# A six-phase transformer kernel: table constants in one load, 512-wide second products in four banks, last transposed scores over six banks, a joint 48-row FFN tile

## The chip, the cores and the metric

One core of a Trainium2 chip. The time is the device time of one execution in microseconds (us), the median of several runs. TensorE (PE) does the matrix products into PSUM, a memory of eight banks of 512 float32 columns per partition. VectorE (DVE), ScalarE (ACT) and GpSimd (POOL) work on 128 partitions; SyncE (SP) only issues transfers here. ScalarE and GpSimd issue transfers too. GpSimd does not read PSUM in this kernel.

## The reference

Four sequences of 512 tokens, width 256, float32. Six residual stages, each behind a layer norm without weights:

```
x = x + 0.5 * ffn0(ln(x))     # gate, up: 256 -> 688, silu(gate) * up, down: 688 -> 256
x = x + attn0(ln(x))          # 16 heads of 16, alibi bias, causal
x = x + 0.5 * ffn0(ln(x))
x = x + 0.5 * moe(ln(x))      # u + 2 shared experts + 16 routed experts of 176, top 4 by sigmoid
x = x + attn1(ln(x))          # rope, 16 query heads, 4 key/value heads, causal
x = x + 0.5 * moe(ln(x))
```

The FFN's three weights are not given as numbers: each element is an index of 0 to 15 into a table `lut` of 16 values, `w = lut[idx]`.

## The kernel before, in words

A phase is a block of its own, with a barrier of all engines at its end: the table stage (`ffn_weights`), then `ffn`, `attn0`, `ffn`, `moe`, `attn1`, `moe`. Within a block each engine has its own program, and semaphores tie them together. X, all 2048 tokens, stays in SBUF. FFN and expert phases run over the four batches, one batch a step, with e counting steps over all phases.

**Precision by three passes.** Each float32 operand is split into a rounded upper part and the rest. ScalarE writes the upper part (a copy into the rounded type fp32r), GpSimd or VectorE the difference. `three_passes` (L203) forms hi x hi, lo x hi and hi x lo into one bank; the first operand of `matmul` after the output is the stationary one, the second the moving one.

**The table stage.** Weights are built by TensorE. VectorE makes masks `idx == k` (L377), two values of k at a time on the two halves of the partitions; ScalarE (L426) and VectorE (L365) make diagonals with the upper and lower parts of the table's values in `DHL`; a product of diagonal and mask (L405), summed over eight pairs, gives upper and lower parts of the weight, which ScalarE and at the last unit VectorE evict (L431, L340). The columns are cut into eight units; SyncE loads their indices by two transfers a unit (L351). ScalarE's program begins with five small transfers for constants (two of the identity, two of the table, one of the values of k), one of the 128-wide identity, and four of X (L265); then it waits for the constants and starts on the diagonals. VectorE's program does the first unit's masks and differences alternately, and in between, after unit 2, the layer-norm statistics of batch 0, for which all of X must be there, and after units 3 and 5 more of layer norm. MASKS has room for 12 masks.

**FFN step.** The hidden width 688 is cut into five tiles of 128 and one of 48 rows. `up(m)`: six products of 512 for gate in bank 2 + m % 2 and six for up in bank 4 + m % 2. ScalarE applies silu (L489), VectorE multiplies with up (L516), ScalarE rounds (L498), GpSimd takes the difference (L531), and two tiles later (LAG = 2) `down(m)` adds the second products in banks 6 and 7. Two tiles remain at the end; the transposes for the next batch's layer norm (L179, banks 0 and 1) stand before them, and their upper and lower parts XH (L184) and XL (L188) are what the next step waits for.

**Second products.** `down_product` (L214) holds four token tiles as two to a bank, banks 6 and 7. Since two sums share a bank, `down_open` (L209) first writes zeros over both banks by two products of a zero tile (L212), and no other product of the step has the start flag. Stationary is the hidden tile of 128 tokens, moving are 256 columns of the weight, upper or lower part. `epilogue_add_dve` (L279) adds a half of each bank to X (L283). In an expert step VectorE does it at the start of the next step, elsewhere at the end.

**Expert step.** 25 tiles: 3 of the shared experts first, then 22 routed. First products in bank 2 + k % 4, relu with bias (L658) into the ring HR of four tiles, routed tiles times the gate (L794), rounded (L671), difference on GpSimd (L705), second products four tiles later. Banks 0 and 1 serve the router (L825), the transposed gates (L832) and layer norm. The products of the second bias (L881) stand before the last tile. In a phase's first step the weights are loaded and split too (L611, L646, L719).

**Attention.** A written plan orders all events by slots. Scores for the row maxima go to banks 0 to 3 (S, L1359, maxima on VectorE L1253, the last S is number 79), transposed scores (ST, L1384, masks L1388 and L1396) in 11 bankfuls a quad of heads to banks 4 and 5 in turn, exponentials on ScalarE (L1187) into the ring PT of 13, and products with V (PV, L1412) in bank 6 or 7. There are 16 quads, so 176 bankfuls. ST of a quad comes nine slots after its S; behind the last S some two quads of ST remain. PV 14 must be done before bankful 167 may be written to PT.

## Time and profile before

| | |
|---|---|
| median of 3 runs | 1505.38 us (1500.53 to 1506.64) |
| the profiled execution | 1502.69 us |
| its span, first to last instruction | 1500.9 us |
| mean granted clock of TensorE | 0.958 |
| busy: PE, DVE, ACT, POOL | 1374.5, 749.7, 633.9, 501.1 us |
| stages by the trace, from about | table 0, FFN 70, attention 181, FFN 447, experts 557, attention 887, experts 1168 us |

The granted clock 1.00 is TensorE's upper level, 2.4 GHz, and 0.50 the lower, 1.2 GHz. TensorE's products are pipelined: the duration in a row is longer than the distance to the next start. In a timeline row the columns are start, time covered, engine, line, instruction, output and inputs, shapes, count; in brackets how long the engine was idle before, and whom it waited for.

### The profile page before, as it was taken

The numbers are of one execution on the slowest core, as the hardware profiler recorded it, in microseconds if no ns is written. First come the engines' busy times: TensorE is split into PE (matmuls) and PEld (weight loads), VectorE is DVE, ScalarE is ACT, GpSimd is POOL, SyncE is SP. The second block draws the span as 40 slices with busy tenths as digits, with TensorE's granted clock in tenths as the row PEclk, the third lists the DMA queues.
The fourth block names the chain that finished last, engine by engine and source line by source line (L and its number), as shares of the span: only waits on it lengthen the run. The fifth ranks groups of instructions, "written<-read, shape, count | busy, mean of one in ns | idle before, by whom it ended". The sixth has DMA issues, their size and how long they took to land. (4 is left out here: it accounts for less than half of the span.)

```text
span 1500.9 us, 23146 instructions
## 1 busy us (share of the span) xinstructions
PE 1374.5 (92%) x8960; PEld 1094.6 (73%) x8960; DVE 749.7 (50%) x1401; ACT 633.9 (42%) x1114; POOL 501.1 (33%) x456
## 2 busy tenths in 40 slices
PE   4899789999969989999999976999997799999998
PEld 2588666666648878889898965666663698988888
DVE  5853467777614345733232426777762364434322
ACT  2433225455433325544444421545444454444343
POOL 0033453233103323444444453232200154435444
PEclk9999989999979998999999988999998799999999
DMA  6000163344100014422121222111110452222223
GB/s 172 1 1 1 35 104 63 46 64 65 23 2 1 1 36 141 146 72 83 63 83 63 93 77 53 39 38 31 35 23 1 134 160 73 91 65 81 75 77 106
DMA packets 57919, 94.51 MB, mean 63 GB/s; under 512 B 13937, under 2 KB 18673, under 8 KB 57745
## 3 DMA queue, kind: packets, MB, share of 16 engines
q1 hardware_dynamic: 48816, 81.57, 19.5%
q0 software_dynamic: 5120, 8.92, 3.7%
q10 hardware_dynamic: 3872, 2.54, 0.7%
q8 instruction: 71, 1.16, 0.3%
q14 instruction: 40, 0.32, 0.1%
HBM read 70.11 MB, written 2.36 MB: 48 GB/s over the span
## 5 line engine op out<-in xcount | busy, mean ns | idle before, releaser
L705 POOL TENSOR_TENSOR HLM<-HFM,HHM 128x512 fp32r<-128x512 f32 x176 | 241.5, 1374 | 269.4 <-ACT HHM L671 269.2
L794 DVE TENSOR_TENSOR HFM<-HR,GB 128x512 f32<-128x512 f32 x176 | 127.9, 729 | 335.1 <-POOL HLM L705 169.4
L1187 ACT ACTIVATE PT<-PS 128x512 f32<-128x512 f32 (+1 forms) x352 | 179.5, 557 | 191.3 <-PE PS L1396 145.0
L205 PE MATMUL PS<-W,HHM 128*128 128x256 f32 (+1 forms) x800 | 232.7, 291 | 15.3 <-POOL HLM L705 15.3
L207 PE MATMUL PS<-W,HHM 128*128 128x256 f32 (+1 forms) x800 | 228.4, 285 | 0.0
L206 PE MATMUL PS<-W,HLM 128*128 128x256 f32 (+1 forms) x800 | 228.2, 285 | 0.0
L205 PE MATMUL PS<-XH,W 128*128 128x512 f32 (+1 forms) x472 | 197.6, 419 | 32.1 <-DVE W L1199 17.2
L1253 DVE TENSOR_REDUCE NM<-PS 128x2 f32<-128x1024 f32 (+3 forms) x224 | 196.2, 910 | 49.6 <-PE PS L1362 48.4
L658 ACT ACTIVATE HR<-PS,B 128x512 f32<-128x512 f32 (+1 forms) x200 | 137.2, 686 | 145.6 <-PE PS L207 143.8
L206 PE MATMUL PS<-XH,W 128*128 128x512 f32 (+1 forms) x472 | 192.6, 408 | 0.0
L207 PE MATMUL PS<-XL,W 128*128 128x512 f32 (+1 forms) x472 | 191.5, 406 | 0.0
L205 PEld LDWEIGHTS PS<-W,HHM 128*128 128x128 f32 (+1 forms) x800 | 153.9, 192 | 29.4 <-POOL HLM L705 22.5
L671 ACT ACTIVATE HHM<-HFM 128x512 fp32r<-128x512 f32 x176 | 111.2, 632 | 125.4 <-DVE HFM L794 62.9
L206 PEld LDWEIGHTS PS<-W,HLM 128*128 128x128 f32 (+1 forms) x800 | 154.2, 193 | 6.3
L207 PEld LDWEIGHTS PS<-W,HHM 128*128 128x128 f32 (+1 forms) x800 | 155.0, 194 | 0.0
L1384 PE MATMUL PS<-QZ,KS 128*128 128x512 f32 (+2 forms) x384 | 136.3, 420 | 18.7 <-ACT PT L1187 17.6
L1359 PE MATMUL PS<-KS,QZ 126*128 126x128 f32 (+3 forms) x512 | 138.8, 365 | 14.4 <-DMA KS<-QKL 9.0
L205 PEld LDWEIGHTS PS<-XH,W 128*128 128x128 f32 (+1 forms) x472 | 93.2, 197 | 48.7 <-DVE W L1199 17.6
L531 POOL TENSOR_TENSOR HL<-HF,HH 128x512 fp32r<-128x512 f32 (+1 forms) x48 | 61.9, 1290 | 176.7 <-ACT HH L498 176.7
L207 PEld LDWEIGHTS PS<-XL,W 128*128 128x128 f32 (+1 forms) x472 | 92.0, 195 | 23.6
L206 PEld LDWEIGHTS PS<-XH,W 128*128 128x128 f32 (+1 forms) x472 | 93.2, 197 | 14.0
L1359 PEld LDWEIGHTS PS<-KS,QZ 126*128 126x128 f32 x512 | 79.7, 196 | 27.8 <-issue 21.5
(140 smaller groups left out, 2335.0 us busy)
## 6 DMA issues: line engine op xcount, KB each, us to landing
GB<-gates SPq DMA_DIRECT2D x64, 256.0 KB, 3.2
WRAW<-in_m_w SPq DMA_DIRECT2D x50, 256.0 KB, 3.1
QZ<-QKH SPq DMA_DIRECT2D x128, 64.0 KB, 2.6
GB<-gates SPq DMA_DIRECT2D x32, 224.0 KB, 3.0
GB<-gates SPq DMA_DIRECT2D x32, 192.0 KB, 2.7
KS<-QKH POOLq DMA_DIRECT2D x80, 64.0 KB, 3.7
GB<-gates SPq DMA_DIRECT2D x32, 160.0 KB, 2.7
QZ<-QKL SPq DMA_DIRECT2D x64, 64.0 KB, 3.8
```

The source lines that it names most:

```text
L205: pe.matmul(psum, w_hi, x_hi, start=start, stop=False)
L206: pe.matmul(psum, w_lo, x_hi, start=False, stop=False)
L207: return pe.matmul(psum, w_hi, x_lo, start=False, stop=stop)
L531: pool.tensor_tensor(HL[0:w, m % 3, :], HF[0:w, m % 3, :], HH[0:w, m % 3, :].bitcast(F32), ALU.subtract).then_inc(fs["hl"], 1)
L658: act.activation(HR[0:w, k % BANKS, :], PS[0:w, 2 + k % BANKS, :], ACT.Relu, bias=B1[0:w, m:m + 1]).then_inc(ms["relu"], 1)
L671: act.activation(HH[0:w, k % 2, :], h_tile(k), ACT.Copy).then_inc(ms["hh"], 1)
L705: pool.tensor_tensor(HL[0:w, k % 2, :], h_tile(k), HH[0:w, k % 2, :].bitcast(F32), ALU.subtract).then_inc(ms["hl"], 1)
L794: dve.tensor_tensor(HF[:, k % 2, :], HR[:, k % BANKS, :], GB[:, n % NG, :], ALU.mult).then_inc(ms["h"], 1)
L1187: act.activation(PT[:, m % RING, 0:w], PS[:, 4 + m % 2, 0:w], ACT.Exp, scale=0.25).then_inc(A["exp"], 1)
L1253: dve.tensor_reduce(dst, src, AX.X, ALU.max, negate=True).then_inc(A["smax"], 1)
L1359: pe.matmul(PS[:, b0 + h, c0:c0 + n], QZ[0:MAXROW, z, qt * P:(qt + 1) * P], KS[0:MAXROW, kidx(a, z), 0:n], start=True, stop=False)
L1384: pe.matmul(dst, KS[:, kidx(a, z), kt * P:(kt + 1) * P], QZ[:, z + heads[0]:z + heads[-1] + 1, kt * P:SEQ], start=True, stop=False)
```

## The change

- `f_lut`, an array of 128 x 80 made on the host, holds the table's values, the values of k and the 64-wide identity; one transfer replaces five. X is loaded by SyncE's queue, between the indices of unit 2 and unit 3.
- `down_product` puts each token tile in a bank of its own, banks 4 to 7: one product with the upper hidden part against both parts of the weight (2 x 256 columns) and one of 256 with the lower hidden part. The first product of a step has the start flag, `down_open` and its tile are gone. The two halves of a bank are added to X one behind the other, four additions for two. The product of the second bias takes both parts in one.
- That takes banks 4 and 5 from others: FFN gate and up tiles sit in banks 0 to 3 and layer norm uses two of these (0 and 2); expert first products have three banks (1 to 3), and router, gates and layer norm bank 0 alone, the two layer-norm halves two tiles apart.
- The 48-row tile: the columns of gate, 16 unused ones and the columns of up make 112 stationary columns, so six products give both, gate in rows 0 to 47 and up in 64 to 111. Upper and lower hidden parts of this tile sit in one tile HREST (rows 0 to 47 and 64 to 111), its weight rows twice in WD, and four products of 512 replace twelve. The difference is VectorE's work now, not GpSimd's.
- In attention, from bankful 158 on (`SHARED_FROM`), transposed scores go over banks 0 to 5 in turn.

```diff
-        def down_open(pe):
-            for jj in range(2):
-                pe.matmul(PS[:, 6 + jj, :].rearrange("p (j n) -> p j n", j=TT), ZERO[:], ZERO[:].unsqueeze(1).broadcast_to([P, TT, P]), start=True, stop=False)
-
-        def down_product(pe, h_hi, h_lo, w_hi, w_lo, stop, done):
+        def down_product(pe, h_hi, h_lo, w, first, stop, done):
             for j in range(TT):
                 tok = slice(j * P, (j + 1) * P)
-                mm = three_passes(pe, PS[:, 6 + j // 2, (j % 2) * D:(j % 2 + 1) * D], h_hi[:, tok], h_lo[:, tok],
-                                  w_hi, w_lo, False, stop and j % 2 == 1)
+                pe.matmul(PS[:, 4 + j, :].rearrange("p (a n) -> p a n", a=2), h_hi[:, tok], w, start=first, stop=False)
+                mm = pe.matmul(PS[:, 4 + j, 0:D], h_lo[:, tok], w[:, 0, :], start=False, stop=stop)
                 if stop and j % 2:
                     mm.then_inc(done, 1)
...
             for jj in range(2):
                 dve.wait_ge(y_done, ONE + e * 2 + jj + 1)
                 xs = X[:, bass.ds(b * TT + 2 * jj, 2), :]
-                dve.scalar_tensor_tensor(out=xs, in0=PS[:, 6 + jj, :].rearrange("p (j d) -> p j d", j=2), scalar=0.5,
+                dve.scalar_tensor_tensor(out=xs, in0=PS[:, 4 + 2 * jj:6 + 2 * jj, 0:D], scalar=0.5,
+                                         in1=xs, op0=ALU.mult, op1=ALU.add).then_inc(x_half, 1)
+                dve.wait_ge(x_half, e * 2 + jj + 1)
+                dve.scalar_tensor_tensor(out=xs, in0=PS[:, 4 + 2 * jj:6 + 2 * jj, D:], scalar=0.5,
                                          in1=xs, op0=ALU.mult, op1=ALU.add).then_inc(x_updated, 1)
...
                             for half in range(2):
                                 sp.dma_start(IX[H * half:H * half + H, c0:c0 + w],
                                              t["f_idx"][:, c0:c0 + w]).then_inc(fs[f"idx{n}"], 16)
+                            if n == 2:
+                                load_x(sp)
...
-                        act.dma_start(ID2[0:H, :], t["c_ident"][0:H, 0:H]).then_inc(fs["lut"], 16)
-                        act.dma_start(ID2[H:P, :], t["c_ident"][0:H, 0:H]).then_inc(fs["lut"], 16)
-                        for half in range(2):
-                            act.dma_start(LB[H * half:H * half + H, :],
-                                          t["L0_ffn_lut"][half * KPAIRS:(half + 1) * KPAIRS].partition_broadcast(H)
-                                          ).then_inc(fs["lut"], 16)
-                        act.dma_start(KV_[:], t["c_lutk"]).then_inc(fs["lut"], 16)
+                        act.dma_start(LC[:], t["f_lut"]).then_inc(fs["lut"], 16)
                         act.dma_start(IDENT[:], t["c_ident"]).then_inc(ident_in, 16)
-                        load_x(act)
-                        act.wait_ge(fs["lut"], 16 * 5)
+                        act.wait_ge(fs["lut"], 16)
...
+                        def up_rest():
+                            pe.wait_ge(fs["silu"], ring(s, FT, FT - 1, 2))
+                            for f in range(DH):
+                                mm = three_passes(pe, PS[0:64 + REST, (FT - 1) % 2, :], WG[:, 0, f, 2 * FULL:],
+                                                  WG[:, 1, f, 2 * FULL:], XH[:, u, f, :], XL[:, u, f, :], f == 0, f == DH - 1)
+                            mm.then_inc(fs["gate"], 1)
...
+                                pe.wait_ge(fs["rest_lo"], s + 1)
+                                for j in range(TT):
+                                    mm = pe.matmul(PS[:, 4 + j, :].rearrange("p (a n) -> p a n", a=2),
+                                                   HREST[0:64 + REST, j * P:(j + 1) * P], WD[0:64 + REST, :, m, :],
+                                                   start=False, stop=True)
...
-                        ln_transpose_pe(pe, g + 1, 1 - u, (0, 1))
+                        pe.wait_ge(fs["h"], ONE + s * FT + FT - 1)
+                        ln_transpose_pe(pe, g + 1, 1 - u, LN_BANKS)
...
-                        ln_lo_dve(dve, g + 1, 1 - u, (0, 1))
+                        dve.wait_ge(fs["hh"], (s + 1) * FT)
+                        dve.tensor_tensor(h_lo(FT - 1), HF[0:REST, (FT - 1) % 3, :], h_hi(FT - 1).bitcast(F32),
+                                          ALU.subtract).then_inc(fs["rest_lo"], 1)
+                        ln_lo_dve(dve, g + 1, 1 - u, LN_BANKS)
                         epilogue_add_dve(dve, e, b)
...
-                                if r == 11:
-                                    ln_lo_dve(dve, g + 1, 1 - par, (0, 1))
+                                if r in (9, 11):
+                                    ln_lo_one(dve, g + 1, 1 - par, r // 2 - 4, 0)
...
-                            if k == 12 and g < LAST:
-                                ln_transpose_pe(pe, g + 1, 1 - par, (0, 1))
+                            if k in (12, 14) and g < LAST:
+                                if k == 14:
+                                    pe.wait_ge(xl_ready, (g + 1) * DH + 1)
+                                ln_transpose_one(pe, g + 1, 1 - par, k // 2 - 6, 0)
...
+                SHARED_FROM = NB * (NQ - 2) + 4
+
+                def st_bank(m):
+                    return 4 + m % 2 if m < SHARED_FROM else (m - SHARED_FROM) % 6
+
+                def st_bank_free(pe, m):
+                    before = [n for n in range(max(m - 8, 0), m) if st_bank(n) == st_bank(m)]
+                    if before:
+                        pe.wait_ge(A["exp"], before[-1] + 1)
+                    elif m >= SHARED_FROM:
+                        pe.wait_ge(A["smax"], maxima(LAST_UNIT - 1))
```

## Rows read from the trace of the kernel before

**Rows 1.** Busy us by stretch: PE, PEld, DVE, ACT, POOL (instructions); clock, DMA share, GB/s.

```profile
0.00:70.30 70.30, 43.67 (x160) 25.97 (x160) 50.66 (x92) 25.16 (x57) 2.02 (x7) 1.00 0.37 92
...
1270.00:1500.90 230.90, 223.82 (x1433) 200.31 (x1431) 74.78 (x155) 100.10 (x158) 101.63 (x77) 0.99 0.25 81
```

**Rows 2.** Timeline of the start, all engines, then VectorE's first statistics.

```profile
0.74 10.35 SPq L351 DMA_DIRECT2D IDX<-in_f_idx  x16
...
4.67 12.49 ACTq L265 DMA_DIRECT2D X<-in_L_attn_x  x4
...
17.19 1.28 ACT L426 ACT_TABLE_LOAD   x1 [17.19 <-issue]
...
18.86 0.28 DVE L365 SCALAR_TENSOR_TENSOR DIAGHL<-IDENT,LUTB,DIAGHL 128x64 fp32r<-128x64 f32 x1 [7.92 <-ACT DIAGHL L426]
...
34.52 1.40 DVE L142 BATCH_NORM_STATS2 LST<-X 128x6 f32<-128x256 f32 x4
```

**Rows 3.** Transfers from 0 to 40 us: a queue's share of 16 engines, then issues.

```profile
q10 hardware_dynamic: 2720, 2.20, 22.6%
...
X<-in_L_attn_x ACTq DMA_DIRECT2D x4, 512.0 KB, 20.5
...
IDX<-in_f_idx SPq DMA_DIRECT2D x4, 172.0 KB, 3.3
...
LUTK<-in_c_lutk ACTq DMA_DIRECT2D x1, 4.0 KB, 6.8
```

**Rows 4.** Timeline of a middle expert step, all engines.

```profile
1303.45 0.40 PE L205 MATMUL PS<-XH,W 128*128 128x512 f32 x1
...
1304.85 0.28 PE L205 MATMUL PS<-W,HHM 128*128 128x256 f32 x1
...
1305.05 0.69 ACT L658 ACTIVATE HR<-PS,B 128x512 f32<-128x512 f32 x1 [0.71 <-PE PS L207]
...
1306.28 0.40 PE L205 MATMUL PS<-XH,W 128*128 128x512 f32 x1
```

**Rows 5.** Timeline of TensorE, attention 0, two heads in one score product.

```profile
298.49 0.39 PE L1384 MATMUL PS<-QZ,KS 128*128 128x512 f32 x1
...
298.72 0.28 PE L1388 MATMUL PS<-MTB,IDB 128*128 128x256 bf16 x1
```

**Rows 6.** Timeline of TensorE at the fifth tile of an expert step.

```profile
1272.36 0.61 PE L212 MATMUL PS<-ZERO 128*128 128x512 bf16 x2
...
1272.92 0.28 PE L206 MATMUL PS<-W,HLM 128*128 128x256 f32 x1
```

**Rows 7.** Timeline of TensorE, the 48-row tile of an FFN step.

```profile
117.59 0.40 PE L205 MATMUL PS<-XH,WGU 128*48 128x512 f32 x1
...
120.35 0.28 PE L205 MATMUL PS<-WD,HH 128*128 128x256 f32 x1
```

**Rows 8.** Timelines of ScalarE, TensorE and VectorE behind the 48-row tile, one step earlier.

```profile
92.21 0.59 ACT L489 ACTIVATE SG<-PS 48x512 f32<-48x512 f32 x1 [1.41 <-PE PS L207]
...
94.36 0.63 ACT L498 ACTIVATE HH<-HF 48x512 fp32r<-48x512 f32 x1 [1.56 <-DVE HF L516]
...
94.81 1.04 PE L179 MATMUL PS<-IDENT,XN 128*128 128x128 f32 x8
...
96.08 1.29 DVE L188 TENSOR_TENSOR XL<-PS,XH 128x512 fp32r<-128x512 f32 x2 [1.76 <-ACT XH L184]
```

**Rows 9.** Timeline of TensorE, then ScalarE, at the end of attention 0.

```profile
412.83 0.89 PE L1384 MATMUL PS<-QZ,KS 128*128 128x512 f32 x2
...
419.36 2.36 PE L1412 MATMUL PS<-PT,V 128*32 128x512 f32 x32
...
429.82 3.68 PE L1412 MATMUL PS<-PT,V 128*32 128x512 f32 x32 [0.69 <-ACT PT L1187]
...
423.91 1.09 ACT L1187 ACTIVATE PT<-PS 128x512 f32<-128x512 f32 x2 [0.66 <-PE PS L1396]
```

**Rows 10.** Timeline of the last additions to X.

```profile
1496.82 1.34 DVE L283 SCALAR_TENSOR_TENSOR X<-PS,X 128x512 f32<-128x512 f32 x2 [4.67 <-PE PS L207]
```

More of the change, by code:

```diff
@@ L323, in pieces_of @@
                     m = (c - 4 * GU) // 512
[L324 removed]
+                    if m == FT - 1:
+                        return [(REST, slice(0, D), lambda part, r0=r0: WD[r0:r0 + REST, part, m, :]) for r0 in (0, H)]
+                    rows = [H, H]
                     return [(rows[half], slice(D * half, D * half + D),
```

168 lines of the change are left out of this document (101 added, 67 removed).

## The prediction

> **What bounds the kernel now.** I read the busy time by stretch first. From 1270 us to the end, in the last expert phase, TensorE works 223.82 of 230.9 us at a granted clock of 0.99. From 0 to 70.3 us, in the table stage, it works 43.67 us and VectorE 50.66 [rows 1]. So the end of a dense phase goes by TensorE's stream; the table stage, and the ends of phases where TensorE waits, go by other things. Next I read the timeline, never the mean duration of a product: a matmul's row includes its passage through the array, and the next one starts earlier. What a product costs is the distance to the next start.
>
> **Start of the table stage.** ScalarE issues four loads of X from 4.67 us, 12.49 us long. Only behind them, at 17.19, come its function table and the first diagonal; VectorE's first difference is at 18.86, and TensorE starts behind that [rows 2]. VectorE has one mask ready by then and nothing it may do next. After the change ScalarE issues two loads and is free at about 2. The constants take one load, issued at 0.9. Landing: 3.3 us as the first index loads do (4.2), or 6.8 as the old constants did (7.7) [rows 3]. First index load: issued by 1.4, landed at 4.7. The table load (1.28 us) runs while ScalarE waits, or after the landing at worst. So VectorE's first difference comes between 5.2 and 9.3; I take 5.5, by the idle queue of the first microseconds. That is 13.3 us earlier, bounds 9.5 and 13.7.
>
> What might give it back: X now stands in SyncE's queue behind the index loads of three units, and five units of indices stand behind X. VectorE wants X at 34.52 today [rows 2], so at 21.2 then. Ahead of X's end lie 1.4 MB of indices, 0.1 MB of constants and 2.1 MB of X. At the rate of the old X queue (2.20 MB in 22.6% of 40 us, 243 GB/s) that is 14.9 us, from 2.9 to 17.8, 3 us in time [rows 3]. The next indices (0.7 MB) follow at 20.7 and are wanted at 23.5. SyncE issued 16 loads in 10.35 us [rows 2]; it issues nothing else here. X landed 20.5 us after its issue before, at up to 27.5 [rows 3]; if it does so again, VectorE stalls 6.3 us in order. The wider units (1392 columns for 1376) add 1.2% to masks, at most 0.6 of VectorE's 50.66 us, 0.4 taken; one more eviction at the end, 0.2. Sum: 12.7 less, bounds 3 and 13.
>
> The Trainium skill (DMA: Bandwidth & Descriptors, on issuing engines not being separate queues) says that loads issued from different engines share the same 16 DMA engines, so spreading them saves only issue time. By that, putting X on SyncE costs no bandwidth, and the gain is ScalarE's issue time; the landing of X above is then the same, and so is the sum.
>
> **Second products.** In the expert phase the first products of a tile, six 512 wide, take 1303.45 to 1304.85, 1.40 us, 233 ns each. The second ones, twelve 256 wide, take until 1306.28, 1.43 us, 119 ns each [rows 4]. The change makes them four of 512 and four of 256: 4 x 0.233 + 4 x 0.119 = 1.41 us. The columns stay, four starts of twelve go, and that is worth only 0.02 us: 200 expert tiles and 40 of the FFN, 4.7 us. Bounds: nothing, and 9 us if a start costs twice this. The moving operand now consists of two pieces of 256. A row shows that form: a transposed score product over two heads starts at 298.49, its follower at 298.72, 230 ns [rows 5]. So the pieces cost nothing. The bias products go from eight to four at the same columns: nothing.
>
> The Trainium skill (TensorE: Matmul & The Clock Gate, what a matmul costs back to back) gives a warm matmul N / 2.4 ns and about 2.5 ns fixed. By that this part gives 2.5 ns x 960 = 2.4 us, by the rows 4.7; the rows' 119 and 233 ns are both above it.
>
> **The opening products.** Two zero products start at 1272.36 and the second real product behind them at 1272.92; without them it would come 0.12 after the first, so they cost 0.44 us [rows 6]. Sixteen steps: 7.0 us. All of it lies on TensorE.
>
> **The 48-row tile.** Gate and up for it take twelve products, 117.59 to 120.35, 2.76 us [rows 7]. Six stay, at 233 ns 1.40: 1.36 less. Its second products, 1.43, become four of 512, 0.93: 0.50 less. Eight steps: 14.9 us. The cover that is gone: silu used to run during the up half. Now from the end of the joint product: silu 0.59 (0.2 after), product 0.68, rounding 0.63, difference on VectorE 0.64 where GpSimd needed 1.3: done 3.0 us after [rows 8]. TensorE meanwhile has a second product (1.41), the transposes (a row of 1.04 with their passage, some 0.8 to the next start) and another second product (1.41), 3.6 us. Then layer norm: VectorE is done with both lower parts (1.29, [rows 8]) at 4.25; TensorE wants them at 3.6 + 0.93 = 4.55. Margin 0.3 us, so I take no stall; if handovers add 0.6, it costs 0.3 a step. The added wait before the transposes, for the product of tile 4, is met two microseconds before. VectorE's doubled epilogue (2.8 us) ends before the next first product is there.
>
> **Three banks, one layer-norm bank.** Relu starts 0.2 us after the first products end and takes 0.69 [rows 4], so a bank is free 0.9 us after; three tiles later is at least 2.8 us. In the middle of a step VectorE now waits between tiles 12 and 13 for ScalarE's rounding behind relu 13: the lower part is ready 5.45 us after tile 12's first products, and TensorE asks at 6.05. VectorE's next product is 1.2 us later, with two tiles (5.7 us) until its second products. No cost; bound 1 us a step.
>
> **Attention's end.** From 412.83 the last 18 score banks are computed through two banks, ScalarE and TensorE taking turns; PV 14 starts at 419.36, PV 15 at 429.82 [rows 9]. With six banks ScalarE runs on. Its exponentials cost 0.54 us apiece at 512 columns [rows 9], by width some 0.42 at 384. Up to PV 14: 413.2 + 5 x 0.54 + 2 x 0.42 + 0.63 for a rounding of the context ([rows 8] has one of the kind) = 417.4, 1.9 earlier. Behind PV 14 (2.3) nine are left that need its buffers: 0.8 until the first, then 5 x 0.54 + 4 x 0.42 = 4.4, some 5.3 in place of 8.1; at the lower clock TensorE's scores set 6.1. So 1.9 + 2.4 = 4.3 us, twice: 8.6 less, bounds 5 and 12; at the upper end PV 15 runs at the full clock too (3.68 us here, 2.36 for PV 14 [rows 9]).
>
> **The longer epilogue.** Where a phase ends in FFN or experts, VectorE's two additions to X stand ahead of everything: 1.34 for two [rows 10]. Now four, and each second waits for its first: 1.34 + 0.1, four times (three barriers and the store of the output), 5.8; in the FFN the shorter last tile makes the first addition start earlier by too little, 0.3 twice. 6.4 us more. Inside a phase it is hidden.
>
> **Sum.** -12.7 - 4.7 - 7.0 - 14.9 - 8.6 + 6.4 = -41.5. The profiled execution took 1502.7 us (span 1500.9), so 1461.2. It lies 2.7 under the median of the three runs, by which it would be 1463.9. I take 1462.
>
> **Rivals.**
> 1. X or the indices behind it land late: six microseconds back, 1468. For it: X took 20.5 us before. Against it: it shared the engines then with all indices, and now stands ahead of five units.
> 2. The layer-norm handover in the FFN, with its 0.3 us margin, and its single bank in the experts become the wait: 0.5 us in 16 steps, 8 us, 1470. For it: every handover ends within half a microsecond of need. Against it: every duration in the sum is a row, and ScalarE and VectorE have no other work there.
> 3. The dense stream earns less than its count, as the second products and opening ones overlap already: 4.7 + 3 lost, 1470. Against it: the distances of starts are steady over tiles.
> 4. Other side: the 512-wide second product with two pieces and 512 columns of accumulation costs more than it looks. It decides at 992 of them (960 and the bias): from 233 + 41.5 / 992 = 275 ns no gain is left, and 290 ns gives 1518. Against it: 230 ns in [rows 5], and the first products write 512 columns at 233.
> 5. TensorE keeps its full clock through attention's end (the lower clock there doubles PV 15 and the output products): 5 us more gain, 1457.
>
> **Chances.** My sum within 1455 to 1467: 0.62. Rival 1: 0.10. Rival 2: 0.12. Rival 3: 0.06. Rival 4: 0.03. Rival 5: 0.07. The range 1453 to 1472 holds the first, most of 5, and the nearer halves of 1 to 3, and leaves out some 0.15. No difference that 0.5% (7.5 us) can tell needs 34 us of loss against the sum: 0.02; slower 0.02; faster 0.96. 0.5% is about what a measurement of this kernel can tell.
>
> **What would show each step.** TensorE's first product before 7 us and the first FFN product near 57.5. X landing before 20. Two L283 groups in an epilogue, 2.8 us. An FFN step of 24.2 us instead of 27.0. A tile of the experts every 2.81 us instead of 2.83, no zero product at the fifth. PV 15 some 4 us nearer to the last S unit. TensorE waiting less than 0.3 us for XL at a step's start. The prediction is wrong if VectorE waits for X, if TensorE waits for XL in every step, or if the second products of a tile take more than 1.43 us.

## The result, and the profile after

The changed kernel takes 1451.32 us (median of 4, 1450.45 to 1453.18), the kernel before beside it 1504.55 (1500.53 to 1506.64): ratio 0.9647, 95% interval 0.9625 to 0.9669. The forecast was 1462, range 1453 to 1472. The direction was right, the gain 53 us where 41.5 were summed, and the time lies below the range. The profiled execution has a span of 1449.5 us (1500.9 before).

The page gives the busy time of each engine and the granted clock in 40 slices:

```profile
PE 1331.6 (92%) x7824; PEld 1025.6 (71%) x7824; DVE 785.4 (54%) x1441; ACT 631.4 (44%) x1115; POOL 489.4 (34%) x450
...
PEclk9999899999989979999999988999998799999999
```

TensorE is 43 us less busy (1374.5 before) for 51 us less span; VectorE is 36 busier. So the gain is mostly time taken off TensorE's stream (products, and how long they take at the lower clock). I divided both traces at the first product of each stage:

| us | table | FFN 0 | attention 0 | FFN 1 | experts 0 | attention 1 | experts 1 |
|---|---|---|---|---|---|---|---|
| before | 70.33 | 118.16 | 258.24 | 114.45 | 334.10 | 277.55 | 328.07 |
| after | 57.59 | 106.86 | 252.00 | 106.04 | 331.12 | 270.30 | 325.59 |
| difference | -12.74 | -11.30 | -6.24 | -8.41 | -2.98 | -7.25 | -2.48 |
| by my sum | -12.7 | -7.9 | -4.3 | -7.9 | -2.3 | -4.3 | -2.3 |

Beyond my sum the two attention stages give 4.9 us, the two FFN stages 3.9 and the two expert stages 0.9. Of the 11.30 us in FFN 0, 1.6 belong to this one execution: it began that stage at a granted clock of 1.00, while the kernel before and two later executions of the changed kernel began it at 0.50 (FFN 0 of 108.45 and 108.29 us in those two).

The start, all engines, answers to [rows 2]:

```profile
0.74 3.77 SPq L355 DMA_DIRECT2D IDX<-in_f_idx  x6
0.87 0.40 ACTq L423 DMA_DIRECT2D LUTC<-in_f_lut  x1
...
1.78 1.28 ACT L427 ACT_TABLE_LOAD   x1 [1.78 <-issue]
...
4.55 2.80 SPq L260 DMA_DIRECT2D X<-in_L_attn_x  x4
5.13 0.58 DVE L384 TENSOR_SCALAR MASKS<-IDX,LUTC 128x696 fp32r<-128x696 int32 x1 [5.13 <-DMA IDX<-in_f_idx]
...
6.16 2.12 PE L413 MATMUL PS<-MASKS,DIAGHL 128*128 128x348 f32 x6 [6.16 <-DVE DIAGHL L372]
...
21.40 1.40 DVE L142 BATCH_NORM_STATS2 LST<-X 128x6 f32<-128x256 f32 x4
```

ScalarE is free at 1.78, the first index load is what VectorE waits for, and its statistics at 21.40 do not wait for X. They come 13.1 us earlier than before, and the first FFN product 12.7, as worked out.

A middle expert tile, TensorE, answers to [rows 4]; then the end of an FFN step behind the transposes, which ends in the next step's first product:

```profile
1265.04 0.40 PE L205 MATMUL PS<-XH,W 128*128 128x512 f32 x1
...
1266.45 0.39 PE L214 MATMUL PS<-W,HHM 128*128 128x512 f32 x1
...
1267.85 0.40 PE L205 MATMUL PS<-XH,W 128*128 128x512 f32 x1
```
```profile
102.67 1.03 PE L179 MATMUL PS<-IDENT,XN 128*128 128x128 f32 x8
104.94 1.09 PE L494 MATMUL PS<-WD,HREST 112*128 112x512 f32 x4
105.87 0.40 PE L205 MATMUL PS<-XH,WGU 128*128 128x512 f32 x1
```

The second products take 1266.45 to 1267.85, 1.40 us for 1.43. The tile distance is 2.81 here and 2.78 to 2.81 over the step, 2.83 before. No bracket stands behind L205 at 105.87: TensorE does not wait for XL. The transposes of two steps stand at 78.57 and 102.67, so an FFN step takes 24.10 us; before it took 26.97 (94.81 [rows 8] to 121.78).

The end of attention 0, TensorE: PV 13, 14, 15 and the output products, which answer to [rows 9]:

```profile
385.67 2.36 PE L1469 MATMUL PS<-PT,V 128*32 128x512 f32 x32
...
388.90 0.70 PE L1441 MATMUL PS<-QZ,KS 128*128 128x512 f32 x2
...
393.71 2.36 PE L1469 MATMUL PS<-PT,V 128*32 128x512 f32 x32 [0.93 <-ACT PT L1245]
...
400.87 2.36 PE L1469 MATMUL PS<-PT,V 128*32 128x512 f32 x32 [1.68 <-ACT PT L1245]
407.56 0.39 PE L205 MATMUL PS<-W,CTXH 128*128 128x256 f32 x1 [4.33 <-POOL CTXL L1206]
```

From bankful 158 (388.90) to PV 15 it is 11.97 us (16.99 before, from 412.83 to 429.82 [rows 9]): 4.81 up to PV 14 (6.53) and 7.16 behind it (10.46). PV 15 takes 2.36 (3.68). Attention 1 reads 11.97 for 17.14, and 2.36 for 4.49.

The last additions of an FFN stage, then SyncE's first issue of the next stage:

```profile
153.80 0.69 DVE L278 SCALAR_TENSOR_TENSOR X<-PS,X 128x512 f32<-128x512 f32 x1
154.53 0.69 DVE L281 SCALAR_TENSOR_TENSOR X<-PS,X 128x512 f32<-128x512 f32 x1
155.14 0.68 DVE L278 SCALAR_TENSOR_TENSOR X<-PS,X 128x512 f32<-128x512 f32 x1
155.85 0.69 DVE L281 SCALAR_TENSOR_TENSOR X<-PS,X 128x512 f32<-128x512 f32 x1
156.83 0.35 SPq L1121 DMA_DIRECT2D PT<-in_a_w  x1
```

Four additions, 2.74 us, then the barrier. From TensorE's last product to the next stage's first it is 10.2, 6.9 and 10.1 us at the three barriers (8.7, 5.2, 8.5 before).

### The profile page after: what moved, and what is told of

It reads as the page before. It is cut to its first block and busy times, and to the rows that moved or that the text cites. A ratio compares the mean times of both kernels' runs of the same rounds, so it can differ in the third digit from the quotient of the medians.

```text
span 1449.5 us, 20939 instructions
## 1 busy us (share of the span) xinstructions
PE 1331.6 (92%) x7824; PEld 1025.6 (71%) x7824; DVE 785.4 (54%) x1441; ACT 631.4 (44%) x1115; POOL 489.4 (34%) x450
## 3 DMA queue, kind: packets, MB, share of 16 engines
HBM read 70.14 MB, written 2.36 MB: 50 GB/s over the span
## 5 line engine op out<-in xcount | busy, mean ns | idle before, releaser
L214 PE MATMUL PS<-W,HHM 128*128 128x512 f32 (+1 forms) x800 | 297.1, 406 | 15.6 <-POOL HLM L751 15.6
L840 DVE TENSOR_TENSOR HFM<-HR,GB 128x512 f32<-128x512 f32 x176 | 133.5, 761 | 319.2 <-ACT HR L704 164.1
L205 PE MATMUL PS<-XH,W 128*128 128x512 f32 (+1 forms) x472 | 196.1, 415 | 38.3 <-DVE W L1257 20.3
L214 PEld LDWEIGHTS PS<-W,HHM 128*128 128x128 f32 (+1 forms) x800 | 151.8, 190 | 61.9 <-POOL HLM L751 25.5
L1417 PE MATMUL PS<-KS,QZ 126*128 126x128 f32 (+3 forms) x512 | 139.7, 366 | 13.8 <-DMA KS<-QKL 8.5
L1441 PE MATMUL PS<-QZ,KS 128*128 128x512 f32 (+2 forms) x384 | 130.5, 411 | 12.1 <-ACT PT L1245 10.6
L205 PEld LDWEIGHTS PS<-XH,W 128*128 128x128 f32 (+1 forms) x472 | 92.4, 196 | 63.4 <-DVE W L1257 21.0
L206 PEld LDWEIGHTS PS<-XH,W 128*128 128x128 f32 (+1 forms) x472 | 92.4, 196 | 13.8
L577 POOL TENSOR_TENSOR HL<-HF,HH 128x512 fp32r<-128x512 f32 x40 | 52.0, 1301 | 118.4 <-ACT HH L534 118.4
L1441 PEld LDWEIGHTS PS<-QZ,KS 128*128 128x128 f32 x384 | 66.3, 192 | 27.4 <-ACT PT L1245 22.4
L1206 POOL TENSOR_TENSOR CTXL<-TP,CTXH 128x512 fp32r<-128x512 f32 x16 | 20.4, 1275 | 181.4 <-ACT CTXH L1252 168.5
```

The source lines that it names most:

```text
L205: pe.matmul(psum, w_hi, x_hi, start=start, stop=False)
L206: pe.matmul(psum, w_lo, x_hi, start=False, stop=False)
L214: pe.matmul(PS[:, 4 + j, :].rearrange("p (a n) -> p a n", a=2), h_hi[:, tok], w, start=first, stop=False)
L840: dve.tensor_tensor(HF[:, k % 2, :], HR[:, k % HRN, :], GB[:, n % NG, :], ALU.mult).then_inc(ms["h"], 1)
L1417: pe.matmul(PS[:, b0 + h, c0:c0 + n], QZ[0:MAXROW, z, qt * P:(qt + 1) * P], KS[0:MAXROW, kidx(a, z), 0:n], start=True, stop=False)
L1441: pe.matmul(dst, KS[:, kidx(a, z), kt * P:(kt + 1) * P], QZ[:, z + heads[0]:z + heads[-1] + 1, kt * P:SEQ], start=True, stop=False)
```

## The experiments

Theory A is the sum on record. Theory B came out of the ledger above: TensorE's clock at the attention ends, 256-wide products that cost more than I counted, and a price for a change in the number of contraction rows. All kernels are timed against the kernel before on the same chip; its median was 1503.7 to 1504.8 in all groups. The changed kernel itself was timed again only in the first and the last group, so a difference of 1 or 2 us between medians of other groups says little; where I can, I read the steps in the traces.

**Yardstick.** 

> The changed kernel once more, unchanged, as the yardstick for the three kernels beside it and to see how far its parts repeat. Both theories: 1451.3 us within 2, ratio 0.9647. What may differ is the clock granted at the start of the two FFN stages (the first step of the second FFN stage ran at granted clock 0.50 in the first trace); theory B says that this moves the time by 1 to 3 us from one execution to another, theory A has no such term.

1451.97 us, ratio 0.9656 (0.9641 to 0.9672). The difference is under the 1 to 3 us that B gave the clock. Stages repeat within 0.3 us but for FFN 0 (108.45 for 106.86), attention 0 (251.09) and experts 0 (330.50): a 1.6 us step in FFN 0's first step, which began at full clock in one execution and not in the other.

**The attention ends.** The six banks taken away, alone added to the kernel before, and taken away with TensorE kept at work:

```diff
# two_banks
-                SHARED_FROM = NB * (NQ - 2) + 4
+                SHARED_FROM = NB * NQ
# two_banks_filled: the same, and behind each group of that tail
+                                for _ in range(3):
+                                    pe.matmul(PS[:, 0, :]..., IDB[:], MTB[:] (4 x 128 columns), start=True, stop=True)
# b_six_banks: before.py
-                                if m >= 2:
-                                    pe.wait_ge(A["exp"], m - 1)
+                                st_bank_free(pe, m)
```

> The changed kernel with the last transposed scores on two banks again, all else kept. Theory A (the sum on record): the two attention ends were worth 4.3 us each by the wait for banks alone, so +8.6 us, 1460 us. Theory B (the ledger of the two traces: with six banks TensorE also stays at its full clock until PV 15, which takes 2.36 instead of 3.7 to 4.5 us): from the start of the last maximum's group to PV 15 17.0 us instead of 12.0 in each attention, PV 15 longer by 1.3 and 2.1, together +13.4 us, 1465 us.

> Two banks as in the kernel beside it, and after each group of transposed scores of that tail three further bf16 products of 512 columns into bank 0, whose result nobody reads: TensorE waits as long for its banks but idles less. It prices the clock alone. Theory A: the clock is no term, the further products can only delay, 1460 to 1464 us. Theory B: PV 15 runs at full clock again (2.4 us), the exponentials' pace over two banks stays: 3 to 4 us less than with two banks and no filling, 1461 us, and the granted clock of the stretch before PV 15 near 1. A third outcome, that the further products push the scores back by their own length at half clock (3 x 0.43 us a group), would show as more than 1466 us.

> The kernel before with that one part of the change: the last transposed scores over six banks. Theory A: -8.6 us, 1496 us. Theory B: -12 to -13.4 us, 1491.5 us, with PV 15 at 2.4 us in both attentions.

1466.90, 1462.32 and 1487.75 us: ratios 0.9747 (0.9724 to 0.9770), 0.9724 (0.9709 to 0.9740), 0.9892 (0.9877 to 0.9907). Taking the six banks away costs 14.9 us, adding them alone gives 16.3. A's 8.6 falls, and B's 12 to 13.4 is somewhat short too. PV 14 and 15 of attention 0 and then the busy time over the stretch (the granted clock is the third number from the end), with two banks, then filled, there with bankful 158 ahead:

```profile
397.09 3.62 PE L1469 MATMUL PS<-PT,V 128*32 128x512 f32 x32
...
408.36 4.49 PE L1469 MATMUL PS<-PT,V 128*32 128x512 f32 x32 [0.69 <-ACT PT L1245]
```
```profile
384.00:418.00 34.00, 25.38 (x164) 12.05 (x164) 6.84 (x12) 13.69 (x27) 2.53 (x2) 0.78 0.00 1
```
```profile
388.44 0.88 PE L1441 MATMUL PS<-QZ,KS 128*128 128x512 f32 x2
...
395.68 2.36 PE L1474 MATMUL PS<-PT,V 128*32 128x512 f32 x32
...
405.30 2.36 PE L1474 MATMUL PS<-PT,V 128*32 128x512 f32 x32
```
```profile
383.00:413.00 30.00, 25.45 (x194) 12.73 (x194) 6.83 (x12) 13.60 (x27) 2.54 (x2) 0.97 0.00 1
```

With two banks the granted clock is 0.78. 30 further products an attention, which do nothing but occupy TensorE, raise it to 0.97, and the kernel is 4.6 us faster by the medians for doing more; the intervals of the two ratios just overlap, but the traces agree (3.3 us less in attention 0, 1.1 in attention 1).

The other 10.3 us are not the banks alone, as the filling products stand in the path: from bankful 158 to PV 14, where the kernel before also runs at full clock, it is 7.24 us filled (388.44 to 395.68) and 6.53 before. So the wait for banks at full clock is 6.53 - 4.81 = 1.7 us up to PV 14 and at most 9.62 - 7.16 = 2.5 behind it, 4.2 an attention, and attention 1 gives the same. I had 4.3. The rest of the 6.2 and 7.3 us that the two stages gained is the clock: PV 15 (1.32 and 2.13 us), and the scores behind PV 14, of which one in the kernel before shows it, 0.80 us where its like at 416.06 took 0.49:

```profile
426.14 0.80 PE L1384 MATMUL PS<-QZ,KS 128*128 128x512 f32 x1 [0.52 <-ACT PT L1187]
```

**The second products.** Each 512-wide one as two of 256 in the same two halves (but for the tile that opens the banks), and all three passes in one half with one addition:

```diff
# split256
+                    pe.matmul(PS[:, 4 + j, 0:D], h_hi[:, tok], w[:, 0, :], start=False, stop=False)
+                    pe.matmul(PS[:, 4 + j, D:], h_hi[:, tok], w[:, 1, :], start=False, stop=False)
# one_add: all tiles, the joint tile and the bias too
+                pe.matmul(PS[:, 4 + j, 0:D], h_hi[:, tok], w[:, 0, :], start=first, stop=False)
+                pe.matmul(PS[:, 4 + j, 0:D], h_hi[:, tok], w[:, 1, :], start=False, stop=False)
-                dve.scalar_tensor_tensor(out=xs, in0=PS[:, 4 + 2 * jj:6 + 2 * jj, D:], ...)
```

> The changed kernel with each second product of 512 columns issued as two of 256 (hi weights into one half of the bank, lo weights into the other), but for the first tile of each step, which opens the banks; the four banks, the two additions and the rest stay. 216 tiles: 40 second-product tiles of the FFN stages less the 8 that open, 192 of the expert stages less the 8 that open. Theory A (the sum on record: 0.02 us a tile, from the width): +4.3 us, 1456 us. Theory B (the pitches in the two traces: 233.3 ns for 512 columns, 116.8 ns for 256 in the changed kernel, 120.0 to 120.8 ns for 256 in the kernel before): if the 120 ns belong to narrow products as such, 216 x 4 x 2 x 3.5 ns = +6 us; if they belong to twelve products that all add into one region, as in the kernel before, nothing, 1451.5 us, since here the two halves alternate.

> The changed kernel with all three passes of the second products, and the last FFN tile's and the bias's two products, adding into the first half of each bank, 256 columns each, so that the epilogue is one addition per pair of banks again and not two. Beside the kernel split256 it prices the second addition. Theory A: the second additions cost 6.4 us in all (16 steps), so 1451.3 + 4.7 (narrow products) - 6.4 = 1449.6 us, and 6.4 less than split256. Theory B: the additions are off the path of the expert stages' inner steps (each next step's second products start 8 us later), only the last one and those ahead of the attention stages count, so 3 us less than split256 at most; and the second products' tile is 1.43 us again as in the kernel before, 1454 us.

1457.54 and 1455.18 us: ratios 0.9691 (0.9662 to 0.9720), 0.9686 (0.9658 to 0.9714), both against executions that spread more than elsewhere. By the medians split256 costs 5.6 us more than the first yardstick, which fits A's 4.3 as well as B's 6. The steps are sharper. With split256 an FFN step takes 24.28 us for 24.10 (four tiles), an expert step at full clock 78.03 for 76.87 (24 tiles): 0.045 and 0.048 us a tile. The undisturbed distance from tile to tile in the expert stages is 2.833 us for 2.795, which is 0.038. So narrow products cost about that wherever they add; A's 0.02 falls, and so does B's thought that alternating halves are free. At full clock 40 FFN tiles and the 150 of the expert steps behind the first make 7.5 to 9.0 us, and 10.8 if the first expert steps earned as much, for the 4.7 of the sum. The whole of split256 shows less, as one expert step fewer than in the changed kernel has a fall of the clock in it. With one_add the gap from TensorE's last product to the next stage is 8.7, 5.3, 8.3 us, and 3.4 to the end, against 10.3, 7.1, 9.8, 4.7 in the yardstick: the second additions cost 6.2 us, all at the four stage ends (6.4 on record). VectorE's end of FFN 0 in one_add:

```profile
154.56 1.29 DVE L279 SCALAR_TENSOR_TENSOR X<-PS,X 128x512 f32<-128x512 f32 x2 [0.19 <-PE PS L493]
156.13 0.35 SPq L1120 DMA_DIRECT2D PT<-in_a_w  x1
```

**The 48-row tile.** Its first products done twice in the changed kernel; and, in the kernel before, its second products read over more rows, those beyond 48 being zero weights:

```diff
# rest_twice
-                            for f in range(DH):
+                            for f in (*range(DH), *range(DH)):
# b_rows128                 # rows_mixed, by step: (64, 96, 112, P)[b]
-                            w = FW[m]
+                            w = P
```

> The changed kernel with the six first products of the 96-row tile of gate and up done twice (the second set starts the sum anew, so the result is the same). It prices the very products that the change took out of each FFN step, next to the same neighbours. Theory A: 6 x 0.2268 = 1.36 us a step, 8 steps, +10.9 us, 1462 us. Theory B: 6 x 0.2333 = 1.40 us a step, +11.2 us, 1462.5 us. The two hardly differ; what would fall is both, if the FFN step had slack elsewhere: under +9 us then, and with ScalarE or VectorE as the step's bound.

> The kernel before with its 48-row second products (the last FFN tile, three passes) read over all 128 rows, the rows beyond 48 of the weights being zero: as many products, as many columns, no change in the number of contraction rows. Theory A: the number of rows costs nothing, 1504.5 us. Theory B (the trace of before shows 0.1 us more between products at each of four changes between 48 rows and 128, that of the changed kernel with 112 rows shows none): -0.4 us a step, 8 steps, -3.2 us, 1501 us, and the FFN step 26.6 us instead of 26.97.

> The kernel before with the second products of its 48-row tile read over 64, 96, 112 and 128 rows in the first, second, third and fourth step of each FFN stage (weights zero beyond 48). The products themselves stay. In the kernel before the four changes between 48 and 128 rows show 0.1 us more each, with 128 rows none. If the price hangs on whether the contraction rows fill the same number of 32-row groups as their neighbours (the 112-row product of the changed kernel shows none), the steps with 64 and 96 rows take 26.97 us and those with 112 and 128 take 26.59. If any number but 48 is free, all take 26.59; if any number below 128 pays, only the last step is short. Time: 2 to 3 us under the kernel before, 1502 us.

1461.74, 1498.08 and 1500.06 us: ratios 0.9716 (0.9686 to 0.9746), 0.9963 (0.9940 to 0.9985), 0.9981 (0.9959 to 1.0003). With rest_twice the FFN step is 25.48 us: six products are 1.38 us, both theories hold. The mixed rows, TensorE, from the transposes of one step to those of the next, with the first second product of the tile between them:

```profile
93.96 1.03 PE L179 MATMUL PS<-IDENT,XN 128*128 128x128 f32 x8
96.35 0.38 PE L205 MATMUL PS<-WD,HH 64*128 64x256 f32 x1
96.57 0.28 PE L206 MATMUL PS<-WD,HL 64*128 64x256 f32 x1
...
120.93 1.03 PE L179 MATMUL PS<-IDENT,XN 128*128 128x128 f32 x8
123.23 0.28 PE L205 MATMUL PS<-WD,HH 96*128 96x256 f32 x1
123.35 0.28 PE L206 MATMUL PS<-WD,HL 96*128 96x256 f32 x1
...
147.52 1.03 PE L179 MATMUL PS<-IDENT,XN 128*128 128x128 f32 x8
...
174.10 1.04 PE L179 MATMUL PS<-IDENT,XN 128*128 128x128 f32 x8
```

From 64 rows the next product starts 0.22 us later, as from 48 (124.17 to 124.39 in the kernel before); from 96 it starts 0.12 later, like any. The steps take 26.97 (64 rows), 26.59 (96) and 26.58 (112); with 128 throughout, 26.59. None of the three hypotheses in the expectation fits: 64 pays and 96 does not. The price is 0.38 us a step, 3.0 us in all, and the changed kernel's 112-row products escape it. The two medians fell by more (5.9 and 3.9) than the FFN steps explain (3.0 and 2.3). In both profiles the expert stages began faster (first bias product after 87.6 to 88.4 us, 90.2 before), and the first step behind has no fall of the clock (78.33 us, 79.84 before); why is open.

**The opening products**, put back:

```diff
+            for jj in range(2):
+                pe.matmul(PS[0:96, 4 + jj, :]..., ZERO[:], ZERO (8 x 64 columns), start=True, stop=True)
```

> The changed kernel with the two bf16 products of zeros put back ahead of the first second products of each step (512 columns each, into two of the four banks, here over 96 rows of output instead of 128). Theory A (the sum on record): 0.44 us a step, 16 steps, +7.0 us, 1458.5 us. Theory B agrees on the steps behind the first of each stage (+0.44 us for each of 12: the FFN step 24.54 us instead of 24.10, the inner expert steps 77.3 instead of 76.87) and expects nothing in the first step of the two expert stages, which waits for its weights: +6 us, 1457.5 us.

1453.54 us, ratio 0.9655 (0.9631 to 0.9679), under 2 us more than the changed kernel. These opening products have 96 rows of output for the 128 of before, and the flag on the first real product stays. The FFN steps are 24.49 (0.39 more), the inner expert steps 77.0 (0.1 more). Both expectations fall for the experts. In an expert step's tail TensorE waits for HLM in any case, which would cover it; the runs do not show that apart. By the steps the term was worth 3 to 4 us in place of 7.0.

**The start.** X issued by ScalarE as before, and the constants in five parts:

```diff
# x_on_act
+                        load_x(act)
# five_loads
+                        for rows, cols in (five parts of LC):
+                            act.dma_start(LC[rows, cols], t["f_lut"][rows, cols]).then_inc(fs["lut"], 16)
```

> The changed kernel with X's first four transfers issued by ScalarE again, ahead of its first table load, as in the kernel before, where these four issues stood 4.67 to 17.16 us on ScalarE's queue. Theory A (the sum on record puts the start's 12.7 us down to the first tables being late, without parting it): most of it comes back, first product at 15 to 18 us, +9 to +12 us, 1461 to 1464 us. The rival (the four issues took 12.49 us because SyncE issued 16 index loads at the same time, of which 6 stand ahead of X now; the same four take 2.80 us on SyncE's queue in the changed kernel): first product at 9 us, +3 us, 1454.5 us.

> The changed kernel with the constants of the table stage loaded in five parts by ScalarE instead of one. Each issue took 0.4 to 0.6 us on ScalarE's queue in the traces, the landing 2.3 us. Four issues more ahead of the table load: ScalarE's first DIAGHL 1.6 to 2.4 us later, the first product, which waited for the index load at 5.13 us until now, 1 to 2 us later, +1 to +2 us, 1453 us. If theory A were right that the number of loads is what cost the start, +5 us or more, 1457 us.

1459.21 and 1455.07 us: ratios 0.9707 (0.9683 to 0.9732), 0.9675 (0.9645 to 0.9705). The first FFN product comes at 65.26 and 63.67 for 57.59. Undone alone, the place of X costs 7.7 us by this product, between the two expectations, and the single load 6.1, as the higher of its two had it. By the medians they cost 7.4 and 3.3; the executions of five_loads spread from 1448.11 to 1459.83, and the profiled one is a long one. With X on ScalarE the first product is at 7.47, only 1.3 late; the rest is lost later. ScalarE's issue of X and VectorE, then transfers with their KB and median us from issue to landing, in x_on_act; then transfers and TensorE's start in five_loads:

```profile
1.98 3.24 ACTq L260 DMA_DIRECT2D X<-in_L_attn_x  x4
...
29.06 1.41 DVE L142 BATCH_NORM_STATS2 LST<-X 128x6 f32<-128x256 f32 x4 [6.26 <-DMA X<-in_L_attn_x]
```
```profile
X<-in_L_attn_x ACTq DMA_DIRECT2D x4, 512.0 KB, 18.6
IDX<-in_f_idx SPq DMA_DIRECT2D x4, 256.0 KB, 15.9
```
```profile
LUTC<-in_f_lut ACTq DMA_DIRECT2D x2, 2.0 KB, 4.1
LUTC<-in_f_lut ACTq DMA_DIRECT2D x1, 4.0 KB, 7.6
```
```profile
12.24 9.13 PE L413 MATMUL PS<-MASKS,DIAGHL 128*128 128x348 f32 x32 [12.24 <-DVE DIAGHL L372]
```

On a queue of its own X lands in 18.6 us (7.8 behind the indices of unit 2), and the indices take 15.9 for 12.0. VectorE stands 6.26 us for X: rival 1, brought about. The Trainium skill (DMA: Bandwidth & Descriptors, Queues, rings and completion order) says each DMA engine takes turns between the queues that have work; both transfers being late together agrees. In five_loads a 4 KB part took 7.6 us, VectorE waited until 11.21, and the first product is 6.1 us late. Neither brings back what the prediction read in the kernel before, an issue of X over 12.49 us: the four issues take 3.24 us here. So the two parts lose their time by other waits than the kernel before did, and do not add up (13.8 for 12.7); what stretched the issue there is open. It may need both, the small loads and X on one queue. The prediction also took the landing of X to be the same on either queue, and it is not: 7.8 us on SyncE's, 18.6 on ScalarE's.

**Clock at the starts, and a router in two parts.** Expert steps take about 76.9 us or, with a fall of the clock in them, 78.4 and more. All 47 falls inside the expert steps, over the 20 traces of this case, start within 1.5 us behind a router's last product (2.4 to 3.4 where it is split), and not every router has one: in the three profiled executions of the changed kernel behind the last of the three in each expert stage, in the kernel before behind the second, in experts 1 behind the first too. Busy time in the changed kernel over a router and over what follows it, twice:

```profile
1337.80:1340.40 2.60, 2.60 (x24) 2.58 (x23) 0.00 (x0) 0.00 (x0) 0.00 (x0) 0.95 0.34 101
1340.60:1343.60 3.00, 3.00 (x10) 2.61 (x11) 0.54 (x1) 1.32 (x3) 1.28 (x1) 0.50 0.00 0
...
1261.00:1263.50 2.50, 2.50 (x25) 2.50 (x23) 0.00 (x0) 0.00 (x0) 0.00 (x0) 1.00 0.29 105
1263.50:1266.50 3.00, 3.00 (x17) 2.54 (x17) 0.53 (x1) 1.96 (x4) 1.78 (x2) 1.00 0.00 0
```
```diff
# router_split
-                                router(s + 1, 1 - par)
+                                router(s + 1, 1 - par, (0, 1))      # k == 17
+                                router(s + 1, 1 - par, (2, 3))      # k == 18
# start_fill, at the start of an expert stage, and 18 bf16 ones ahead of the last output projection
+                            for _ in range(16):
+                                pe.matmul(PS[:, 3, :], XH[:, par, 0, 0:P], XH[:, par, 0, :], start=True, stop=True)
# narrow_last: in the step b == BATCHES - 1 the products and the addition of one_add
```

> The changed kernel with the router's 24 thin products (16 columns each) of the next batch issued as 12 behind tile 17 and 12 behind tile 18 instead of 24 in one row. In the traces the granted clock falls to 1.2 GHz for the 3 us behind some of these rows and not behind others; expert steps then take 78.4 us instead of 76.87. Theory B (the clock falls because TensorE multiplies thin products for 2.8 us on end; this is a part of the time that the change did not touch and that hides some of its gain): all inner expert steps near 76.9, four to five of six times 1.5 us, -6 to -7 us, 1444.5 us. The rival (what the router costs is its own time and the clock is set by something else, such as where the step stands in time): 1451.5 us, within 1.5, with steps of 78.4 us as often as before.

> The changed kernel with products that nobody reads in three kinds of gaps: 16 fp32r products of 512 columns at the start of each expert stage, while the first weights arrive (gap 5.2 to 6.9 us), and 18 bf16 products of 512 columns between PV 15 and the last output projection of each attention stage (gap 4.33 us). Theory B (stages start at 1.2 GHz because TensorE stood idle): the first expert tile takes 5.7 us instead of 7.67 and the output projection 2.9 us instead of 4.4: 2 x 2 + 2 x 1.4 = -6.8 us, 1444.7 us. The rival (the first expert step waits for its weights whatever the clock, which is also why the changed kernel's shorter tiles earn nothing there): only the projections count, -2.8 us, 1448.7 us. A third: the filling products end late and push the first true one back, over 1452 us.

> The changed kernel with the last step of each stage in the manner of the kernel one_add (three passes of 256 columns into the first half of the banks, one addition per pair of banks), the other twelve steps as they are. Theory A (each second addition costs 0.4 us in every step, 6.4 in all, evenly): a quarter of it less, -1.6 us, plus 60 narrow tiles x 0.02 = +1.2, so no change, 1451 us. Theory B (the second additions cost only at the four stage ends, 1.3 to 1.7 us each by the stage ends of one_add beside those of the changed kernel, 6.0 in all; a narrow tile costs 0.045 us, 60 of them 2.7 us): -3.3 us, 1448 us.

1466.82, 1445.57 and 1445.92 us: ratios 0.9740 (0.9717 to 0.9764), 0.9597 (0.9575 to 0.9619), 0.9597 (0.9574 to 0.9620). The split router is a miss: the clock still fell behind some halves, and ScalarE now stands waiting for the later logits (the router's scores). So the runs show where the clock falls, and not what decides it. Two waits of router_split around one router, in us: total, times, longest; HHM and HLM are the upper and lower hidden parts:

```profile
ACT SC L681 <- PE PS L871: 7.5, 1, 7.5
...
PE PS L214 <- POOL HLM L751: 2.2, 1, 2.2
```

In the changed kernel these are 4.7 and 0.4; whether they make all of the 15 us is not shown. The filled starts hold: the granted clock over the first 3.3 us of products of experts 1 is 1.00 (0.50 before the filling), the first bias product comes after 86.6 us instead of 90.3, and the output products run at 1.00. In experts 0 it comes after 88.5 for 89.9, and the stage as a whole is no shorter (331.1 us). The FFN stage behind still starts at 0.50. The Trainium skill (TensorE: Matmul & The Clock Gate, HAM oscillation) describes TensorE losing its clock in waits and starting the next block of work cold; the trace agrees. narrow_last gave 5.7 us where B had 3.3. Its stage ends do not explain that: three are 1.3 to 1.8 us shorter, the one behind experts 0 is not (10.1 us), and attention 0 alone is 2.2 us shorter than in the first yardstick, which no theory has.

> The changed kernel with both edits that paid: the filling products of start_fill and the narrow last step of narrow_last. If their gains add up: 1451.6 - 6.0 - 5.7 = 1440 us. The two may also share a part (narrow_last started its attention stages at a higher clock, and the filling products raise the clock at starts too): then 1442 to 1444 us.

> The changed kernel again, as the yardstick on the same chip for the kernel beside it. 1451.6 us, within 3.

> The kernel best again (filling products at stage starts and ahead of the last output projection, narrow last step of each stage), beside the unchanged changed kernel on one chip. Its first five times spread from 1439.8 to 1449.0 us, with the median not under those of its two halves. If the two halves add up, 8 to 11 us under the changed kernel; if they share their gain, or if the chip of the first time was slower, 4 to 7 us under it.

Best first gave 1448.42 us, ratio 0.9623 (0.9595 to 0.9651), with executions from 1439.8 to 1449.0. Again, beside the changed kernel on one chip: 1443.64 (1441.69 to 1446.24), ratio 0.9591 (0.9577 to 0.9606), against 1451.82 (1450.20 to 1454.22), ratio 0.9652 (0.9637 to 0.9668). That is 8.2 us under the changed kernel on the same chip, less than 6.0 + 5.7, so the gains do not simply add up. One reason stands in its trace: there the clock falls behind all six routers, in the changed kernel behind two.

## Why the prediction was right in direction and wrong in size

| term of the sum | on record | measured | by |
|---|---|---|---|
| start | -12.7 | -12.7 | both traces; undone alone, single load 6.1, X's place 7.7 |
| 512-wide second products | -4.7 | -7.5 to -10.8 | 0.038 to 0.048 us a tile, split256 |
| opening products | -7.0 | -3 to -4 | open_kept |
| 48-row tile | -14.9 | -18.0 | 2.25 us a step |
| attention ends | -8.6 | -13.5 to -16.3 | both traces, two_banks, b_six_banks; banks 8.4 of it, the rest clock |
| longer epilogue | +6.4 | +6.0 to +6.2 | stage ends, one_add |
| sum | -41.5 | -48 to -56 | measured -51.4 by span, -53.2 by medians |

- **Attention's end is the step that failed, in its clock.** The wait for banks was priced right, 4.3 us an attention for about 4.2. But the sum left the lower clock of before where it was: I took TensorE keeping its full clock, rival 5, as a separate case with a chance of 0.07, although fewer waits of TensorE are what the edit makes. The two attentions gained 13.5 us for 8.6, beyond my bound of 12. Rival 5's 5 us came out (4.9), in part by luck: it put them down to PV 15 and the output products. PV 15 gave 3.45, the scores behind PV 14 most of the rest, and the output products little: they still run at half clock from 408.4 us on, behind a 4.33 us wait that six banks do not touch. By itself this miss gives the 1457 of rival 5, inside the range; the 3.9 us of the FFN stages and the 0.9 of the expert stages took the time out of it.
- **The 512-wide products were undersized, inside their bounds.** I compared 12 x 119 with 4 x 233 + 4 x 119, numbers rounded to a nanosecond from spans rounded to 10; the 0.02 us was the size of that rounding. I had 9 us as the bound if a start cost twice as much. In the expert stages this miss and that of the opening products nearly cancel: the steps gained 4.7 and 3.6 us a stage, for 3.8. The near agreement there is luck.
- **The 48-row tile: one mechanism was not seen.** Products 1.38 for 1.36, and 0.87 us for 0.50 on the second ones (2.87 us of the step less 1.38, 0.39 for the opening and 5 x 0.045); 0.38 of that is the price of going between 48 and 128 rows, which stood in the trace of before as starts 0.21 and 0.22 apart. The sign on record, an FFN step of 24.2 us, does not follow from the sum: 1.36 + 0.50 + 0.44 + 0.10 off 26.97 is 24.6. So the 24.10 measured confirms the sign and not the sum. The 0.3 us margin of the layer norm (rival 2) held: no step waits.
- **The opening products were oversized.** 0.44 us is right in the FFN (0.39) and nearly nothing in the experts. Rival 3 named this overlap but put it down to all of the stream.
- **Start and epilogue** came as worked out in size. X landed in time, 7.8 us after its issue; put back on ScalarE's queue it gives rival 1. That the four issues of X are what held ScalarE for 12.49 us is read from the trace of before; in x_on_act they take 3.24 us in the same place, so their place alone does not do it.
- **Rival 4**, costlier 512-wide products, is excluded: 233 ns.
- **The first expert step of a stage** earns 0.3 us at most instead of 0.9; the first bias product comes after 90.0 and 90.3 us, before after 90.3 and 90.2. In that step the weights are still being split, which may cover it; no run took that apart.

The measured terms bracket the measured gain, and their upper ends exceed it. FFN 1 gained 8.4 us where four steps and its end make 9.8. It starts at a granted clock of 0.54 (416.5 to 422.5; 0.77 over 446.8 to 452.8 before), and b_six_banks shows this late start too (first transposes after 25.74 us, 24.25 before). The faster attention end is not enough to bring it about: open_kept, one_add and x_on_act have that end too and start FFN 1 at 0.72 to 0.76. What decides it is open.

## What to carry to other kernels

An edit that removes waits of TensorE can earn the clock as well as the wait, as here, so price both and give the full clock the larger chance where the waits go. Where a term is a difference of two pitches times hundreds, take the pitches from long rows of starts to a tenth of a nanosecond, or keep the whole of it as a range. Where two edits meet at a stage end, an exception for the last step can be the cheap one: narrow products and one addition there, wide ones elsewhere.

## What was not expected of the hardware

- TensorE with 30 products more in an attention's end is 4.6 us faster over two of them: the clock went from 0.78 to 0.97.
- A product over 48 or 64 contraction rows next to products over 128 starts 0.1 us late at each change (four gaps, 0.38 us a step); with 96, 112 or 128 rows there is none.
- Two 256-wide products cost about 0.01 us more than one of 512 (0.038 to 0.048 us for four).
- Behind 24 products of 16 columns in a row TensorE can stand at 0.50 for 3 us, 1.5 us lost; two like rows in one stage did and did not.
- Four issues of X on ScalarE's queue took 12.49 us behind six small loads and 3.24 us behind two.
- A 4 KB part of the constants took 7.6 us to land among index loads, where one load of 40 KB took 2.3.
